# A graph-network kernel on one core: the last group's bias and sums, its last unit, x of batch 1, and a stage order of each engine's own

### What is the reference?

```python
h = einsum('bnd,ed->bne', x, fc_in_w) + fc_in_b
w_eff = w * clip(d, 0, 1) @ w.T
for _ in range(8):                       # Euler steps, dt = 1/8
    f = alph * 0.5 * (adj @ h - h) + h @ w_eff - h + x0
    h = h + dt * f
x = layernorm(x + h)                     # over the 128 features, eps 1e-5
adaptive = softmax(relu(node_vec1 @ node_vec2), axis=1)
outputs = [x]
for a in (adj, adj, adaptive):           # x1 = x * rowsum(a), twice
    x1 = x * a.sum(1)[None, :, None]; outputs.append(x1)
    x1 = x1 * a.sum(1)[None, :, None]; outputs.append(x1)
x = layernorm(x + concat(outputs, 2) @ W + b)
```

### Which lines change?

One list still orders all stages, but an entry may name the engines that it is for (`"As@DVE"`), so that each engine has an order of its own; PE's first products, formerly one stage, are five (`yf`), and the products C1 to C58 and fc are stages too. The low part of x of batch 1 is made by DVE, no longer by POOL. In the last group DVE adds the bias, the sums of squares come from ACT's accumulator, one pass for each batch, and some small DVE operations are fused or done by batch. In the last unit PE multiplies the adaptive part first, ACT scales the bias, POOL adds it to the adaptive part, and DVE does the last scaling.

```diff
-ORDER = [("gate",), ("splitx", 0), ("ATd", 0), ("ATd", 1), ("AT", 0), ("ATd", 2), ("AT", 1), ("ATd", 3),
-         ("wT",), ("AT", 2), ("AT", 3), ("splitx", 1), ("As", 0), ("y1", 0), ("C1",), ("Ah", 0), ("Rsum", 1),
+ORDER = [("yf", 0), ("splitx", 0), ("gate",), ("yf", 1), ("ATd", 0), ("ATd", 1), ("AT", 0), ("yf", 2),
+         ("ATd", 2), ("AT", 1), ("ATd", 3), ("wT",), ("AT", 2), ("AT", 3), ("C1",), ("yf", 3), ("yf", 4),
+         ("Rsum", 1), ("Ah@POOL", 0), ("C2@PE",), ("Ah@POOL", 1), ("As@DVE", 0), ("y1@PE", 0),
+         ("splitx@ACT+DVE", 1), ("As@ACT", 0), ...
...
-         ("nr2", 3, 1), ("O1", 4, 1), ("W", 3, 3, 0), ("O1", 4, 2), ("ss2", 3, 2), ("W", 3, 3, 1),
-         ("O1", 4, 3), ("sq2", 3, 3), ("nr2", 3, 2), ("ss2", 3, 3), ("O2", 4, 0), ("sq1", 4, 0),
+         ("sd1@DVE", 3, 3), ("ss2@DVE", 3, 2), ("O1", 4, 1), ("ss2@ACT", 3, 2), ("W", 3, 3, 0), ("O1", 4, 2),
+         ("nr2", 3, 2), ("O1", 4, 3), ("W", 3, 3, 1), ("out", 3, 2), ("sq1", 4, 0), ("O2", 4, 0),
...
+def run(engine, stages):
+    for name, *index in ORDER:
+        stage, _, only = name.partition("@")
+        if stage in stages and (not only or engine in only.split("+")):
+            stages[stage](*index)
...
 # ACT, squares of the last group (second norm alike)
+if g == L:
+    for b in range(nb):
+        last = nc.scalar.activation(sq[:, 0, b, :], unit(h, g, u)[:, b, :], ACT.Square,
+                                    accum_out=ss[0][:, u, b:b + 1])
...
 # ACT, mix
-if g == L:
-    nc.scalar.activation(plain[:, u % 2, :, :], MIX_BANKS[mix_set(g, u)][0][:, :, 0:D], ACT.Copy)
+if last_unit(g, u):
+    act.wait_ge(tail_made, 1)
...
 # POOL
-def deviation1(g, u):
-    if g == L:
-        for b in range(SIZES[g]):
-            last = nc.gpsimd.tensor_scalar(sd_diag[:, u % 2, b, :], ident[:, :], sd[0][:, u, b:b + 1], None, ALU.mult)
+if last_unit(g, u):
+    nc.gpsimd.tensor_tensor(parts[:, 0, :, :], parts[:, 0, :, :], bias_sd, ALU.add)
...
 # DVE, split_x
-if n == 0:
+if n < 2:
...
 # DVE, mix: in the last group too, but not in its last unit
+for t in range(2):
+    last = v.scalar_tensor_tensor(unit(res, g, u)[:, b, :], bias_c[:, :], sd[0][:, u, b:b + 1],
+                                  pair[:, t, 0:D], ALU.mult, ALU.add)
 # DVE, sum1 and sum2: no tensor_reduce in the last group
+def scale2(g, u):                        # DVE
+    if last_unit(g, u):
+        for b in range(SIZES[g]):
+            last = v.tensor_scalar(unit(outb, g, u)[:, b, :], unit(res, g, u)[:, b, :], r2[:, u, b:b + 1], None, ALU.mult)
...
 # PE, mix
-if g == L:
-    for t in range(2):
-        last = pe.matmul(pair[:, t, 0:D], sd_diag[:, u % 2, t, :], bias_c[:, :], start=False, stop=True)
+if last_unit(g, u):
+    adaptive(0)
+    adaptive(1).then_inc(tail_made, 1)
+    main(0)
+    main(1).then_inc(wide_made, 1)
```

More of the change, by code:

```diff
@@ L113, in graph_resnorm_kernel @@
         RF = sb("RF", [P, I3, J3, D])
-        spent = RF[:, :, :, :].rearrange("p i j d -> p (i j) d")
-        sd_diag = spent[:, 0:4, :].rearrange("p (u b) d -> p u b d", u=2)
-        plain = spent[:, 4:8, :].rearrange("p (u b) d -> p u b d", u=2)
+        bias_sd = RF[:, 0, 0:2, :]
         binom = sb("binom", [P, STEPS + 1])
@@ L160, in graph_resnorm_kernel @@
             sem, ("ident_step", "gate_exp", "gate_step", "row_exp", "row_ready", "d_step"))
-        at_ready, at_high, at_low, x0_low = map(
-            sem, ("at_ready", "at_high", "at_low", "x0_low"))
+        at_ready, at_high, at_low, xd_low = map(
+            sem, ("at_ready", "at_high", "at_low", "xd_low"))
         nv_zeroed, nv_high, nv_low, xts_scaled = map(
@@ L193, in graph_resnorm_kernel @@
             sem, ("sq2_done", "ss2_step", "rt2_done", "nr2_step", "out_ready"))
-        diag_made, plain_taken = map(sem, ("diag_made", "plain_taken"))
+        tail_made, bias_scaled, part_full, out_last = map(
+            sem, ("tail_made", "bias_scaled", "part_full", "out_last"))
         stored = [sem(f"stored{i}") for i in range(NT)]
         L = G - 1
-        ORDER = [("gate",), ("splitx", 0), ("ATd", 0), ("ATd", 1), ("AT", 0), ("ATd", 2), ("AT", 1), ("ATd", 3),
[7 rows of a table removed]
-                 ("splitx", 4), ("softe", 0), ("R", 2, 0), ("R", 2, 1), ("softn", 0), ("wpa",), ("soft", 1),
-                 ("y1", 3), ("y2", 3), ("softe", 1), ("splitxT", 3), ("R", 2, 2), ("soft", 2), ("softn", 1),
[20 rows of a table removed]
+        ORDER = [("yf", 0), ("splitx", 0), ("gate",), ("yf", 1), ("ATd", 0), ("ATd", 1), ("AT", 0), ("yf", 2),
+                 ("ATd", 2), ("AT", 1), ("ATd", 3), ("wT",), ("AT", 2), ("AT", 3), ("C1",), ("yf", 3), ("yf", 4),
+                 ("Rsum", 1), ("Ah@POOL", 0), ("C2@PE",), ("Ah@POOL", 1), ("As@DVE", 0), ("y1@PE", 0),
+                 ("splitx@ACT+DVE", 1), ("As@ACT", 0), ("C2@ACT",), ("As", 1), ("Ah@ACT", 0), ("Ah@ACT", 1),
+                 ("y1@ACT+DVE", 0), ("Rsum", 2), ("Rsum", 3), ("Rsum", 4), ("As", 2), ("Ah@POOL", 2), ("C34@ACT",),
+                 ("y1@PE+DVE", 1), ("C34@PE",), ("A2", 0), ("Rsum", 5), ("splitxT@SP", 0), ("splitx@SP", 1),
+                 ("Ah@POOL", 3), ("splitxT@POOL", 0), ("splitx@POOL", 1), ("C58@PE",), ("A2", 1), ("fc",), ("A2", 2),
+                 ("A2", 3), ("As@DVE", 3), ("Rsum", 6), ("Rsum", 7), ("row@ACT",), ("y1@ACT", 1), ("C58@ACT",),
+                 ("Ah@ACT", 2), ("As@ACT", 3), ("Ah@ACT", 3), ("nv",), ("A2e@ACT", 0), ("A2e@ACT", 1), ("RC@DVE",),
+                 ("A2e@DVE", 0), ("A2e@DVE", 1), ("A2e", 2), ("row@DVE",), ("A2e", 3), ("splitxT@ACT", 0),
+                 ("RC@ACT",), ("y2", 0), ("RClo",), ("splitxT@POOL", 1), ("splitx@POOL+SP", 2), ("splitxT@SP", 1),
[3 rows of a table added]
+                 ("vback",), ("R", 1, 1), ("R", 1, 2), ("R", 1, 3), ("splitx", 4), ("wpa",), ("softe", 0),
[23 rows of a table added]
@@ L242, in graph_resnorm_kernel @@
                  ("T", 3, 0), ("sq1", 3, 0), ("O2", 3, 1), ("splitxT", 15), ("sq2", 2, 3), ("R", 14, 0), ("R", 14, 1),
[14 rows of a table removed]
[20 rows of a table added]
         def places(*names):
-            return {stage: i for i, stage in enumerate(s for s in ORDER if s[0] in names)}
+            mine = [(name.partition("@"), index) for name, *index in ORDER]
+            return {(stage, *index): i for i, (stage, index) in enumerate(
+                (stage, index) for (stage, _, only), index in mine
+                if stage in names and (not only or "PE" in only.split("+")))}
@@ L292, in columns_of, with last_unit @@
             return slice(FIRST_SLOT[g] * D, (FIRST_SLOT[g] + SIZES[g]) * D + (0 if g else NV))
+        def last_unit(g, u):
+            return (g, u) == (L, NT - 1)
         def flat(tile):
@@ L302, in split_done @@
         def split_done(engine, n):
-            engine.wait_ge(xs_low if n else x0_low, max(n, 1))
-        def run(stages):
-            for stage in ORDER:
-                if stage[0] in stages:
-                    stages[stage[0]](*stage[1:])
+            engine.wait_ge(xs_low if n >= 2 else xd_low, n - 1 if n >= 2 else n + 1)
+        def run(engine, stages):
[3 more added lines that the diff above has]
+                    stages[stage](*index)
         block = ctx.enter_context(nc.Block())
@@ L368, in store @@
                 q = NT * g + u
-                sp.wait_ge(out_ready, q + 1)
+                if last_unit(g, u):
+                    sp.wait_ge(out_last, 1)
+                else:
+                    sp.wait_ge(out_ready, q + 1)
                 sp.dma_start(out_v[:, STARTS[g]:STARTS[g + 1], u, :],
                              unit(outb, g, u)).then_inc(stored[q % NT], 16)
-            run({"splitx": next_x, "splitxT": next_xT, "nr2": store})
+            run("SP", {"splitx": next_x, "splitxT": next_xT, "out": store})
             for n in range(B - 2, B):
@@ L507, in square1 @@
                     act.wait_ge(left_drained, left_at[("O2", g, u)] + 1)
+                nb = SIZES[g]
+                if g == L:
+                    if u == 0:
+                        act.wait_ge(ss1_step, STAT * (q - 1) + 1)
+                    for b in range(nb):
+                        last = nc.scalar.activation(sq[:, 0, b, :], unit(h, g, u)[:, b, :], ACT.Square,
+                                                    accum_out=ss[0][:, u, b:b + 1])
+                    last.then_inc(sq1_done, 1)
+                    return
                 if q:
                     act.wait_ge(ss1_step, STAT * (q - 1) + 1)
-                nb = SIZES[g]
                 nc.scalar.activation(sq[:, 0, 0:nb, :], unit(h, g, u), ACT.Square).then_inc(sq1_done, 1)
@@ L527, in mix @@
                 at = w_at[("W", g, u, half)]
-                act.wait_ge(wide_made, at + 1)
+                if last_unit(g, u):
+                    act.wait_ge(tail_made, 1)
+                else:
+                    act.wait_ge(wide_made, at + 1)
                 if at:
                     act.wait_ge(res_full, mix_before(g, u, at))
-                if g == L:
```

(225 more changed lines are left out.)

### Where does the old version spend its time?

The page is one execution under the profiler, slowest core; times in us unless marked ns, Lnnn a source line. Parts: engine busy times, 40 slices in busy tenths (PEclk is TensorE's granted clock), DMA queues, the critical chain, the costliest instruction groups (busy, mean ns, idle before and its releaser), DMA issues.

```text
span 401.8 us, 6028 instructions
## 1 busy us (share of the span) xinstructions
PE 386.0 (96%) x2073; PEld 341.4 (85%) x2073; DVE 238.0 (59%) x694; ACT 178.4 (44%) x497; POOL 151.4 (38%) x171
## 2 busy tenths in 40 slices
PE   7899999999999999999999999999999999998990
PEld 3678979899989888898999888999998888998890
DVE  7866725353645885655555336466735338568875
ACT  5525422443354353354454224355544234645655
POOL 2423303331562574155235433225624531224372
PEclk9999999999999999999999999999999999999997
DMA  8901101010110000111121002010100000001101
GB/s 259 289 2 52 52 2 52 2 52 2 27 54 1 2 14 13 42 51 42 39 74 46 0 2 78 0 54 13 40 1 29 0 2 26 26 13 41 41 14 52
DMA packets 16373, 16.10 MB, mean 40 GB/s; under 512 B 1564, under 2 KB 11036, under 8 KB 16344
## 3 DMA queue, kind: packets, MB, share of 16 engines
q1 hardware_dynamic: 16056, 15.20, 12.2%
q10 hardware_dynamic: 288, 0.52, 0.4%
HBM read 11.53 MB, written 4.19 MB: 39 GB/s over the span
## 4 chain that ended last, share of the span: by engine, by line
PE 86%; DVE 8%; ACT 3%; issue 2%; DMA 1%; POOL 0%; POOLq 0%; SPq 0%; ACTq 0%; DVEq 0%
PE left L300 14%; PE left L299 14%; PE left L298 14%; PE right_pair L298 8%; PE right_pair L300 8%; PE right_pair L299 8%; PE wide L298 4%; PE wide L300 4%; PE wide L299 4%; PE tail L300 1%; PE tail L299 1%; PE tail L298 1%; PE turn L1185 1%; ACT late L560 1%; DMA Z<-in_adjT 1%
## 5 line engine op out<-in xcount | busy, mean ns | idle before, releaser
L652 POOL TENSOR_TENSOR adapt<-adapt 128x256 f32<-128x256 f32 x32 | 23.5, 736 | 75.0 <-ACT adapt L536 75.0
L602 POOL TENSOR_TENSOR x_lo<-x_in,x_hi 128x512 fp32r<-128x512 f32 x15 | 19.5, 1300 | 52.7 <-ACT x_hi L468 52.7
L613 POOL TENSOR_TENSOR y0T_lo<-xt_in,y0T_hi 128x512 fp32r<-128x512 f32 x16 | 21.1, 1320 | 38.3 <-ACT y0T_hi L475 38.3
L620 POOL TENSOR_TENSOR U_lo<-Z,U_hi 128x512 fp32r<-128x512 f32 (+1 forms) x20 | 21.4, 1072 | 37.2 <-ACT U_hi L499 37.2
L491 ACT ACTIVATE Z_hi<-right_pair 128x128 fp32r<-128x128 f32 x64 | 17.4, 273 | 38.2 <-PE right_pair L300 38.0
L536 ACT ACTIVATE adapt<-tail,a 128x256 f32<-128x256 f32 x60 | 25.0, 469 | 10.8 <-PE tail L300 10.6
L298 PE MATMUL left<-U_hi,A3T_hi 128*128 128x512 f32 (+2 forms) x80 | 28.4, 355 | 0.8 <-POOL U_lo L620 0.8
L300 PE MATMUL left<-U_hi,A3T_lo 128*128 128x512 f32 (+2 forms) x80 | 28.1, 351 | 0.0
L300 PE MATMUL left<-Z_hi,A3T_lo 128*128 128x512 f32 (+2 forms) x80 | 28.0, 350 | 0.0
L656 POOL TENSOR_TENSOR late<-late,adapt 128x256 f32<-128x256 f32 x32 | 23.6, 737 | 11.6 <-DVE late L955 10.0
L298 PE MATMUL left<-Z_hi,A3T_hi 128*128 128x512 f32 (+2 forms) x80 | 27.9, 349 | 0.0
(11 more groups left out here) (259 smaller groups left out, 1205.6 us busy)
## 6 DMA issues: line engine op xcount, KB each, us to landing
xt_in<-in_xT SPq DMA_DIRECT2D x16, 256.0 KB, 2.9
x_in<-in_x SPq DMA_DIRECT2D x15, 256.0 KB, 3.3
out<-late SPq DMA_DIRECT2D x12, 256.0 KB, 2.3
late<-in_adjP SPq DMA_DIRECT2D x4, 256.0 KB, 5.4
out<-late SPq DMA_DIRECT2D x8, 128.0 KB, 1.8
Z<-in_adjT SPq DMA_DIRECT2D x3, 256.0 KB, 4.7
x_in<-in_x ACTq DMA_DIRECT2D x1, 256.0 KB, 2.8
Z<-in_adjT ACTq DMA_DIRECT2D x1, 256.0 KB, 4.8
```

Source lines behind the costliest of these rows:

```text
L602: nc.gpsimd.tensor_tensor(xs[1][:, n % 2, :, :].rearrange("p t d -> p (t d)"), x_in[:, n % GB, :], f32(xs[0][:, n % 2, :, :].rearrange("p ...
L613: nc.gpsimd.tensor_tensor(yT[0][1][:, n % 2, :], xt_in[:, n % GB, :], f32(yT[0][0][:, n % 2, :]), ALU.subtract).then_inc(xts_low, 1)
L620: nc.gpsimd.tensor_tensor(U[1][:, t, columns], flat(Z1[:, t, z, :]), f32(U[0][:, t, columns]), ALU.subtract).then_inc(u_low, 1)
L652: nc.gpsimd.tensor_tensor(parts[:, 0, :, :], parts[:, 0, :, :], parts[:, 1, :, :], ALU.add).then_inc(adapt_sum, 1)
```

### What were the times without the change?

| | before |
|---|---|
| time, median of 3 runs | 403.82 us (403.72 to 403.89) |
| profiled execution: its own time / its span | 403.55 us / 401.8 us |
| busy PE / DVE / ACT / POOL | 386.0 / 238.0 / 178.4 / 151.4 us |
| PE busy, 0 to 15 us of the span | 11.40 us |
| PE busy, 15 to 300 us | 285.00 us |
| PE busy, 300 to 380 us | 77.88 us |
| PE busy, 380 to 402 us | 11.69 us |

### What happened to the run time?

Run time went down by 1.5%.

| | before | after |
|---|---|---|
| median | 403.77 us (403.67 to 403.89, 4 runs) | 397.75 us (397.63 to 397.89, 4 runs) |
| profiled execution: time / span | 403.55 / 401.8 us | 397.88 / 396.1 us |
| first product of A2 on PE, by the chain | 16.61 us | 15.69 us |
| first product of the last group's O2 | 374.51 us | 372.17 us |
| first product of the last unit's W | 389.69 us | 384.72 us |

The time falls by 6.0 us: ratio 0.9851, 95% interval 0.9836 to 0.9866. The gap between the two columns is 0.92 us at A2, 2.34 us at O2, 4.97 us at the last unit, 5.40 us at PE's end and 5.70 us at the end of the span. (The two profiled executions lie 5.67 us apart, the medians 6.02.)

What follows compares the result with a forecast made beforehand. The prediction took PE to bound the kernel from 15 to 300 us and on until the last group, where ACT, POOL and DVE take over. 1.1 + 1.6 + 1.0 + 1.2 = 4.9 us gave 398.9 us, range 396.8 to 401.8.

Steps and rivals of the forecast that it cites:

- The start: At PE's start: x_lo of batch 1 moved from POOL to DVE shortens DVE's pair to about 1.4 us; 1.1 us won.
- The two waits ahead of the last group: PE's waits for DVE's mixing (1.3 us) and POOL's U_lo (0.8 us), filled by PE's new list; 1.6 of 2.1 us.
- The bias products off PE: Last group: four bias products of 0.61 us leave PE, three ahead of the last unit; 1.0 of 1.8 us won.
- the strongest way to a slower kernel: ACT's eight squares become two passes each, 3.4 us more; with new waits offsetting those closed, 404.8 us; slower 0.05.
- The last unit: Adaptive passes start before the main product ends, fourth bias product and POOL's last addition leave; DVE and squares add work; 1.2 us.

### Why the prediction came out near, and where its steps failed

**The main cause.** The kernel got 6.0 us faster mainly because in the last stretch the new operations and the new order of the stages were made together. Each engine takes its list in order, so an input that PE needs comes only when all that stands ahead of it in DVE's or ACT's list is done. The new order put alone into the kernel before, from the second norm of group 3's first unit on, gave 1.0 us (402.83 us). The new operations with the old order there took 404.37 us, with the new start in them, which is worth about 1.05 us by itself (402.74 us with only the split of x of batch 1 moved to DVE): so, if the two add, about 1.6 us lost. Both together with the start took 397.75 us. Of the 6.0 us about 1.05 belong to the start and 1.0 to the order alone; the rest, about 4 us and the 1.6 that the operations alone lose, is had only when both are there.

The chain of work that ended last shows what moved. In the kernel before it left PE at 353.6 us, in group 3, and ran on mostly through DVE and ACT. With the new operations in the old order it left PE at 353.1 us, with the new order alone at 376.8 us, with both at 382.5 us. DVE's share of it was 8%, 7%, 4% and 2% of the span.

Each half alone ran with a list made for the other operations, so what it would give with a list of its own is not shown, nor whether one new order for all engines would have done.

**The limit before the last group: PE forecast, DVE's and ACT's lists found.** The prediction took PE as the bound, so that a microsecond won in its list reaches the end, until the last group. For the start that held. But the chain had left PE 21 us ahead of the last group's stage O2 (374.51 us), and there a gap of PE was not a win by itself.

**The start, 1.1 us forecast: right.** POOL's subtraction beside DVE's was taken as the reason why DVE's last two low parts of A1 took 2.37 us. With only that subtraction moved to DVE the pair took 1.29 us and the kernel 402.74 us, 1.05 us less. The Trainium skill's page SBUF — State Buffer, section "Who interferes with whom", says that a DVE instruction with two inputs in SBUF contends with a GpSimd instruction (POOL's) that reads SBUF, and calls the lock on the ports that they share exclusive. The trace agrees: POOL's operation ran from 9.85 to 11.21 us, and DVE's second, from 10.0 us, took 1.77 us instead of 0.68 and ended at 11.77, 0.56 us behind POOL's.

**The two waits ahead of the last group, 1.6 of 2.1 us: the waits went, but not for the reason given.** PE waited 1.3 us for DVE's mixing ahead of the second half of W in group 3's last unit, and 0.8 us for POOL's U_lo in the last group's O2. In the trace of the whole change both are gone, and PE's gain there is 2.3 us (1.4 between A2 and O2, 0.8 behind that). But the prediction said that the stage O1 of the last unit between the two halves of W, and the second half before O2, was enough. With exactly that exchange in the kernel before the time was 403.55 us, within the noise of 403.79: the wait came back as one of 1.5 us for DVE, whose sum for the transposes stood behind a reduce that waited for ACT. The step looked at PE's list alone; the new list also moves that reduce behind the sum, in DVE's own order.

**The bias products off PE, 1.0 of 1.8 us: mis-sized, and not a win by itself.** The prediction cut 1.8 us, the three bias products ahead of the last unit, down to 1.0, since DVE and ACT are close behind PE. In the trace of the whole change the last unit's start gained all 1.8 us. Yet the bias moved to DVE alone made the kernel 1.1 us slower (404.88 us), with waits of 1.2 and 1.1 us of PE for DVE.

**ACT's sums: the term left out.** The prediction named the split squares as the strongest way to a slower kernel, 3.4 us more on ACT, and as a cost in the last unit's sum. It put at nothing what they take from DVE: eight reduces of 0.41 us, 3.3 us. With the reduces put back into the changed kernel it took 399.64 us, 1.9 us more. The price on ACT was too high as well: 0.42 us is a pass over both batches, while the split passes take one batch each. A pair of them fills 0.70 us (385.16 to 385.86 us), the single pass 0.42, so each pair costs 0.28 us more; over the whole kernel ACT is busy 1.6 us longer (178.4 and 180.0 us).

**The last unit, 1.2 us forecast, 0.73 measured.** From its first product to the end of the span it took 12.11 us and now takes 11.38. The adaptive part was to start on ACT before the main product ends; it does, but by 0.43 us only, as it first waits 0.6 us for ACT, which still has squares and the bias to scale. POOL's addition behind the mixing is gone, but POOL now adds the bias ahead of the mixing, which starts 2.21 us behind PE's end, not 0.95. PE's own part of the unit is 0.43 us shorter, the way to the mixing 1.26 us longer, and the rest 1.56 us shorter. The adaptive part first was not tried alone, nor the scaled bias on ACT, nor the fused operations on DVE.

So 4.9 us was forecast and 6.0 measured. By the places of the stages in the two profiled executions, which lie 5.7 us apart, the start gave 0.9 us, the two waits 2.3, the bias products 1.8 and the last unit 0.7, where 1.1, 1.6, 1.0 and 1.2 were forecast. Two terms were too small by 1.5 us together and two too large by 0.7, so that the total came nearer than its parts is in part luck. And the terms were added as wins of their own, while two of them, made alone, gave nothing or lost 1.1 us.

### What carries over to other kernels?

A wait of the busiest engine is won only if the engines that feed it also reach its next input earlier: read, for each input, what stands ahead of it in its maker's list and what that waits for. In a short last stretch the operations and the order of every engine belong together; tried one by one, either half of such a change can look useless or harmful. An engine that is 59% busy over the span can be 94% busy in a stretch, as DVE is here from 375 to 385 us; there eight reduces given back to it cost 1.9 us. So what a change moves is counted on the engine that it relieves as well as on the one that it loads, and the chain that ended last tells where which engine leads.

### What did the runs show of the hardware?

Reading ACT's accumulator added next to nothing to the passes. Two passes over 128x128 with the accumulator read behind each start 0.29 us apart (385.16 and 385.45 us) and fill 0.70 us; each read of 0.20 us overlaps the next instruction by about 0.1 us. The two scaling passes of the same shape right behind them, which give no sum, take 0.69 us. What the sums cost ACT is the split: one pass over both batches takes 0.42 us. The reduce that they replace takes DVE 0.41 us for the pair.

A POOL subtraction beside a DVE subtraction, both with two inputs in SBUF, held DVE's for over a microsecond: the pair took 2.37 against 1.29 us, all of the difference in its second operation (1.77 us where the others took 0.68 to 0.69). POOL's own took 1.36 us, where the median of its 15 of this shape is 1.30.
